# Five stages of a two-batch layer stack written as one stage, with a chain of steps for each batch

### What is the reference?

```
x = x + tanh(g_xattn[2]) * L2_xattn(layernorm(x), ctx)            # 16 heads of width 8, keys from ctx
x = x + tanh(g_ffn[2])   * L2_ffn(layernorm(x))                   # round to fp8, one 128x128 product
a = relu(mha(n, n, n, causal) @ Wo1 + bo1)                        # n = layernorm(x), keys from n itself
c = relu(mha(ctx, ctx, layernorm(n + a)) @ Wo2 + bo2)             # keys from ctx
c = layernorm(c + c)
f = layernorm(c + relu(c @ Wf + bf))
x = x + tanh(g_xattn[3]) * f
h = float_quantize(relu(layernorm(x) @ w1.T + b1))
x = x + tanh(g_ffn[3]) * float_quantize(h @ quantized(w2).T + quantized(b2))
```

### What does the change do?

The last five stages become one, `chain`. Every step becomes a function of the attention's number and the batch, with semaphores for each batch, and each engine gets one list of calls for all of it, in which steps of the two batches from different stages stand side by side. A table, `HOME`, gives each step its banks of PSUM. ScalarE makes all copies of the strips, of the strips with maxima and of the sums; VectorE keeps the reductions, the low parts, the rounding, the division and the norms. The rounding, the product and the last layer are done for one batch at a time. The calls of `keep_warm` are placed anew.

```diff
-        third = attention(c, 2, "Q")
-        product = fp8_product(c)
-        own = attention(c, 3, "Q", own_keys=True, causal=True, finish="relu_add")
-        fourth = attention(c, 4, "P", finish="relu_twice")
-        last = last_layer(c, out)
+        rest = chain(c, out)
...
+HOME = {
+    "raw": ((1, 7), (7, 2), (1, 7),),
+    "queries": ((1, 7), (7, 7), (1, 7),),
+    "strips": ((1, 7), (1, 7), (1, 1),),
+    "scores1": (((1, 2), (1, 2)), ((1, 2), (1, 2)), ((1, 2), (4, 5)),),
+    "scores0": (((3, 4), (5, 6)), ((6, 7), (3, 7)), ((3, 4), (1, 2)),),
+    "maxima": ((3, 1), (1, 7), (7, 6),),
...
+def chain(c, out):
...
+        both = lambda n: [sem(f"{n}{b}") for b in range(B)]
+        halves = lambda n: [both(f"{n}_{k}_") for k in range(2)]
+        at = lambda step, a, b: HOME[step][a - 2][b]
+        bank = lambda step, a, b: c.bank[at(step, a, b)]
...
+    idle = c.bank[0]
...
+    @run.tensor
+    def _(pe):
...
+        def scores(a, b, n):
+            pe.wait_ge(qs_done[b], a - 1)
+            if a == 3:
+                pe.wait_ge(ks_done[b], 1)
+            banks, Ks = pair(f"scores{n}", a, b), c.Ks[a - 1]
+            if a == 3:
+                seed(banks, 0)
+            for g in range(4):
+                for k in range(2):
+                    rows = strip(2 * n + k)
+                    last = pe.matmul(banks[:, k, toks(g)], Qs[b][rows, g, :], Ks[rows, g, toks(b)],
+                                     start=a != 3, stop=True, skip_group_check=a == 3)
+            last.then_inc(s_full[n][b], 1)
...
+        def turn(a, b):
+            pe.wait_ge(o_taken[b], a - 1)
+            for g in range(4):
+                last = pe.transpose(bank("turn", a, b)[:, toks(g)], OS[b][:, toks(g)], c.ident)
+            last.then_inc(t_full[b], 1)
...
+        turn(3, 0)
+        sums(3, 1, 0)
+        turn_back(3, 0)
+        sums(3, 1, 1)
+        result(3, 0)
+        keep_warm(c, pe, 1, idle)
+        turn(3, 1)
+        raw(4, 0)
+        keep_warm(c, pe, 1, idle)
+        queries(4, 0)
+        turn_back(3, 1)
+        keep_warm(c, pe, 1, idle)
+        result(3, 1)
+        keep_warm(c, pe, 2, idle)
+        strips(4, 0)
+        raw(4, 1)
+        keep_warm(c, pe, 3, idle)
+        queries(4, 1)
+        scores(4, 0, 1)
+        scores(4, 0, 0)
+        keep_warm(c, pe, 3, idle)
+        strips(4, 1)
+        keep_warm(c, pe, 3, idle)
+        maxima(4, 0)
+        scores(4, 1, 0)
+        keep_warm(c, pe, 1, idle)
+        weights(4, 0, 0)
+        scores(4, 1, 1)
+        pe.wait_ge(max_done[0][1], 3)
+        weights(4, 0, 1)
+        keep_warm(c, pe, 1, idle)
+        sums(4, 0, 0)
+        maxima(4, 1)
+        sums(4, 0, 1)
+        weights(4, 1, 0)
+        weights(4, 1, 1)
+        turn(4, 0)
+        sums(4, 1, 0)
+        turn_back(4, 0)
+        sums(4, 1, 1)
+        result(4, 0)
...
+    @run.scalar
+    def _(act):
...
+        def maxima(a, b):
+            act.wait_ge(nm_full[b], a - 1)
+            s.copy(Qn[b][:, :, :].rearrange("p g q -> p (g q)"), bank("maxima", a, b)).then_inc(qn_done[b], 1)
...
+        def sums(a, b):
+            act.wait_ge(o_full[b], 2 * (a - 1))
+            s.copy(OS[b][:, :], bank("sums", a, b)).then_inc(o_taken[b], 1)
...
+        maxima(4, 0)
+        exps(4, 0, 0)
+        exps(4, 0, 1)
+        maxima(4, 1)
+        sums(4, 0)
+        exps(4, 1, 0)
+        exps(4, 1, 1)
+        turned_back(4, 0)
+        sums(4, 1)
+        turned_back(4, 1)
...
+    @run.vector
+    def _(dve):
...
+        normalise(3, 0)
+        finish(3, 0)
+        entry(4, 0)
+        normalise(3, 1)
+        whole_queries(0)
+        lows(4, 0)
+        finish(3, 1)
+        entry(4, 1)
+        whole_queries(1)
+        maxima(4, 0, 1)
+        lows(4, 1)
+        maxima(4, 0, 0)
+        maxima(4, 1, 0)
+        maxima(4, 1, 1)
...
```

More of the change, by code:

```diff
@@ L81, in sb, with beside, passed @@
         return tile
+    def beside(self, region):
+        at = [self.c.regions[region][0]]
+        def sb(what, shape, dt=F32):
+            tile = self.c.nc.alloc_sbuf_tensor_at(f"{self.name}_{what}", shape, dt, offset=at[0])
+            at[0] += -(-width(shape[1:]) * BYTES.get(dt, 4) // 32) * 32
+            assert at[0] <= self.c.regions[region][1], (self.name, what)
+            return tile
+        return sb
+    def passed(self, eng):
+        eng.wait_ge(self.c.cleared, self.index)
     def enter(self, eng):
@@ L284, in _ @@
                 routed.on_sync(sp)
[L285 to L289, removed]
+                rest.on_sync(sp)
             @block.gpsimd
@@ L297, in _ @@
                 routed.on_gpsimd(pool)
[L298 to L302, removed]
+                rest.on_gpsimd(pool)
             @block.tensor
@@ L310, in _ @@
                 routed.on_tensor(pe)
[L311 to L315, removed]
+                rest.on_tensor(pe)
             @block.scalar
@@ L323, in _ @@
                 routed.on_scalar(act)
[L324 to L328, removed]
+                rest.on_scalar(act)
             @block.vector
@@ L336, in _ @@
                 routed.on_vector(dve)
[L337 to L341, removed]
+                rest.on_vector(dve)
         with nc.Block() as block:
@@ L1907, in experts1 @@
     return run
-def fp8_product(c):
+HOME = {
[5 more added lines that the diff above has]
+    "maxima": ((3, 1), (1, 7), (7, 6),),
+    "weights0": (((6, 7), (1, 2)), ((5, 6), (2, 3)), ((6, 7), (1, 2)),),
+    "weights1": (((4, 5), (4, 5)), ((4, 5), (4, 5)), ((1, 2), (3, 4)),),
+    "sums": ((6, 2), (1, 2), (7, 1),),
+    "turn": ((1, 1), (1, 7), (7, 1),),
+    "result": ((1, 1), (1, 7), (7, 1),),
+    "rounded": ((7, 1),),
+    "product": ((7, 1),),
+    "values": (None, (1, 4),),
+    "keys": (None, (2, 3),),
+    "key_strips": (None, (7, 3),),
+    "normal": ((7, 7),),
+    "first": ((7, 7),),
+    "first_back": ((7, 7),),
+    "normal_last": ((7, 7),),
+    "hidden0": ((7, 6),),
+    "hidden1": ((1, 7),),
+    "second": ((1, 7),),
+}
@@ L1912, in fp8_product @@
+def chain(c, out):
     nc = c.nc
-    with stage(c, c.name("fp8"), "P") as st:
+    with stage(c, c.name("chain"), "Q") as st:
         sem, sb, run = st.sem, st.sb, Programs()
[L1915 to L1942, removed]
-            for b in range(B):
[L1944 to L1950, removed]
-            for b in range(B):
[L1952 to L2002, removed]
@@ new lines, in chain, with pair @@
+        later = st.beside("P")
+        both = lambda n: [sem(f"{n}{b}") for b in range(B)]
+        halves = lambda n: [both(f"{n}_{k}_") for k in range(2)]
+        at = lambda step, a, b: HOME[step][a - 2][b]
+        bank = lambda step, a, b: c.bank[at(step, a, b)]
+        def pair(step, a, b):
+            low, high = at(step, a, b)
+            return c.P[:, low:high + 1:high - low, :]
+        T = [sb(f"q_strips{b}", [128, 4, 4, 4, DK], F32R) for b in range(B)]
+        Qs = [sb(f"Qs{b}", [128, 4, 128], F32R) for b in range(B)]
@@ new lines, in chain @@
+        Qn = [sb(f"Qn{b}", [128, 4, 128], F32R) for b in range(B)]
+        PrT = [[sb(f"PrT{b}{j}", [128, 4, 128]) for j in range(4)] for b in range(B)]
+        OS = [sb(f"OS{b}", [128, 512]) for b in range(B)]
+        rec = [sb(f"rec{b}", [128, H]) for b in range(B)]
+        ON, ONT = ([sb(f"{n}{b}", [128, 128]) for b in range(B)] for n in ("ON", "ONT"))
+        stats, mv, ve = sb("stats", [128, B, 6]), sb("mv", [128, B, 2]), sb("ve", [128, B])
+        stat_done, var_done, eps_done, rooted = both("stat"), both("var"), both("eps"), both("rooted")
@@ new lines, in chain @@
+        raw_turned, lt_done, q_full, q_whole, q_high, q_low, z_full, qs_done = (
+            both(n) for n in ("raw_turned", "lt_done", "q_full", "q_whole", "q_high", "q_low", "z_full", "qs_done"))
+        zeroed, nm_full, qn_done, o_full, o_taken, t_full, rec_done, on_done, ont_full, ont_done, out_full, out_taken = (
+            both(n) for n in ("zeroed", "nm_full", "qn_done", "o_full", "o_taken", "t_full", "rec_done", "on_done",
+                              "ont_full", "ont_done", "out_full", "out_taken"))
@@ new lines, in chain @@
+        s_full, max_done, w_full, exp_done = (halves(n) for n in ("s_full", "max_done", "w_full", "exp_done"))
+    Tk = [later(f"k_strips{b}", [128, 4, 4, 4, DK], F32R) for b in range(B)]
+    whole, t_out = ([later(f"{n}{b}", [128, D]) for b in range(B)] for n in ("whole", "t_out"))
+    xq, qT, y8, yb = (later(n, [128, B, D], BF16) for n in ("xq", "qT", "y8", "yb"))
+    work = later("work", [128, B, 5, D])
+    gated_row, gated_xn, fT = later("gated_row", [128, 2, D]), later("gated_xn", [128, B, D]), later("fT", [128, NTOK])
@@ new lines, in chain @@
+    hq, y = later("hq", [128, HC, NTOK], F8), later("y", [128, B, D], F16)
+    k_full, k_high, k_low, ks_full, ks_done, v_full, v_done, kept, cleared_strips = (
+        both(n) for n in ("k_full", "k_high", "k_low", "ks_full", "ks_done", "v_full", "v_done", "kept", "k_zeroed"))
+    e_sum = both("e_sum")
```

(237 more changed lines are left out.)

386 lines of the change are left out of this document (added).

### What did one profiled run look like?

One profiled execution on the slowest core, in us unless ns is written; L12 is line 12 of the kernel. 1 busy time (PEld: TensorE's weight loads), 2 busy tenths in 40 slices (PEclk: granted clock), 3 DMA queues, 4 the chain that ended last, 5 costly groups with the idle time before them and its releaser, 6 DMA issues.

```text
span 221.4 us, 4445 instructions; the slowest of 8 cores (219.5 to 221.4 us)
## 1 busy us (share of the span) xinstructions
PE 204.3 (92%) x1703; PEld 150.7 (68%) x1721; DVE 126.4 (57%) x400; ACT 86.3 (39%) x233; POOL 55.0 (25%) x85
## 2 busy tenths in 40 slices
PE   0799979899999999999999999999999999999992
PEld 0677668699999667649978866764476655675451
DVE  1269993578855666457486245547565166627433
ACT  2029995472324324413442312440344523261110
POOL 1200439587894100021020010002330002001510
PEclk9999999999999999999999999999999999999999
DMA  6999999500000069850000000000000000000000
GB/s 190 273 282 303 346 324 342 183 0 3 1 1 3 0 207 349 252 192 0 0 4 1 3 0 0 3 0 3 0 0 0 3 3 0 0 3 0 1 0 24
DMA packets 3908, 18.27 MB, mean 83 GB/s; under 512 B 816, under 2 KB 1200, under 8 KB 3248
## 3 DMA queue, kind: packets, MB, share of 16 engines
q1 hardware_dynamic: 3744, 16.88, 24.4%
q0 software_dynamic: 144, 1.11, 1.6%
HBM read 17.86 MB, written 0.13 MB: 81 GB/s over the span
## 4 chain that ended last, share of the span: by engine, by line
PE 74%; DVE 12%; POOL 5%; issue 4%; DMA 2%; ACT 1%; POOLq 0%; DVEq 0%; ACTq 0%
PE P L385 13%; PE P L1307 6%; PE P L1054 5%; PE P L1299 4%; PE P L1278 4%; PE P L1259 4%; PE P L1039 3%; PE P L1041 3%; PE P L1040 3%; PE P L675 3%; POOL experts_ew_low L357 2%; PE P L697 2%; PE P L685 2%; PE P L1784 2%; PE P L1806 2%
## 5 line engine op out<-in xcount | busy, mean ns | idle before, releaser
L385 PE MATMUL P<-zeros 128*128 128x512 bf16 x205 | 54.1, 380 | 0.8 <-ACT attn_Qs L1433 0.2
L385 PEld LDWEIGHTS P<-zeros 128*128 128x128 bf16 x221 | 20.6, 100 | 15.3
L1500 DVE TENSOR_REDUCE attn_q_strips<-P 128x8 fp32r<-128x1024 f32 x16 | 19.6, 1225 | 6.1 <-PE P L1278 5.9
L1440 ACT ACTIVATE attn_PrT<-P 128x512 f32<-128x512 f32 x32 | 17.1, 597 | 10.4 <-PE P L1299 10.3
L486 POOL TENSOR_TENSOR rstd<-attn_ve,minus_half 128x1 f32<-128x1 f32 x8 | 4.6, 577 | 59.1 <-DVE attn_ve L478 59.1
L1095 ACT ACTIVATE experts_gelu<-P 128x256 f32<-128x256 f32 (+1 forms) x24 | 9.0, 383 | 14.8 <-PE P L1041 10.8
L357 POOL TENSOR_TENSOR experts_ew_low<-ew,experts_ew_high 128x704 fp32r<-128x704 f32 x8 | 14.1, 1760 | 0.6
L1039 PE MATMUL P<-experts_x_high,experts_ew_high 128*128 128x256 f32 (+1 forms) x48 | 14.1, 293 | 0.0
L486 POOL TENSOR_TENSOR rstd<-attn_in_ve,minus_half 128x1 f32<-128x1 f32 x8 | 4.4, 551 | 38.7 <-DVE attn_in_ve L478 38.5
L1307 PE MATMUL P<-attn_PrT,V 128*9 128x128 f32 x256 | 13.6, 273 | 0.0
L1041 PE MATMUL P<-experts_x_low,experts_ew_high 128*128 128x256 f32 (+1 forms) x48 | 13.5, 282 | 0.0
(11 more groups left out here) (296 smaller groups left out, 421.8 us busy)
## 6 DMA issues: line engine op xcount, KB each, us to landing
ew<-in_ew SPq DMA_DIRECT2D x8, 544.0 KB, 23.6
ew<-in_ew SPq DMA_DIRECT2D x1, 4096.0 KB, 16.4
pack_router<-in_router SPq DMA_DIRECT2D x1, 1360.0 KB, 27.1
router_pack_expert_bias<-in_expert_bias SPq DMA_DIRECT2D x1, 1280.0 KB, 19.8
pack_ones<-in_ones POOLq DMA_DIRECT2D x1, 1088.0 KB, 13.2
pack_attention<-in_attention SPq DMA_DIRECT2D x1, 1024.0 KB, 19.0
pack_rows<-in_rows SPq DMA_DIRECT2D x1, 861.0 KB, 11.2
pack_last<-in_last SPq DMA_DIRECT2D x1, 576.0 KB, 27.8
```

The costliest lines, as they stand in the source:

```text
L385: pe.matmul(bank, c.warm[:, 0:128], c.warm[:, :], start=True, stop=True)
L1440: s.activation(PrT[b][j][:, :, :].rearrange("p g q -> p (g q)"), pair[j // 2][:, j % 2, :], ACT.Exp).then_inc(exp_done, 1)
L1500: v.tensor_reduce(T[b][:, :, 2 * n:2 * n + 2, 3, 0].rearrange("p g j -> p j g"), pair[n].rearrange("p j (g k) -> p j g k", g=4), AX.X, ALU ...
```

### How fast was the old version?

| | before |
|---|---|
| times of 3 runs | 223.88, 241.7, 241.7 us |
| profiled execution | 224.16 us |
| its span, slowest core (core 4) | 221.4 us |
| spans of the 8 cores | 219.5 to 221.4 us |
| busy: TensorE, VectorE, ScalarE, GpSimd | 204.3, 126.4, 86.3, 55.0 us |
| products of `keep_warm` (205) | 54.1 us of TensorE's time |
| granted clock of TensorE, slowest core | 0.999 |
| chain of waits, by engine | PE 74%, DVE 12%, POOL 5%, issue 4%, ACT 1% |

### Did it help?

Change in run time: -3.2%.

| | before | after |
|---|---|---|
| undisturbed times | 223.47, 223.88 us | 215.95, 216.21, 216.48, 217.34 us |
| ratio, 95% interval | | 0.9679 (0.9621 to 0.9737) |
| profiled execution; its span, slowest core | 224.16; 221.4 us | 220.4; 218.6 us (core 4) |
| fillers (products of `keep_warm`) in the last five parts, by the source | 151 | 79 |
| VectorE, ScalarE busy in the last five parts | 48.5, 29.6 us | 43.6, 35.6 us |

What follows compares the result with a forecast made beforehand. The order, two batches going through each stage together, was taken to bound 89.0 us; 18 us of attention waits plus 5 made 23, less 12 given back left 11 saved: 224 less 11 is 213 us, between 204 and 221.

Steps and rivals of the forecast that it cites:

- 11 us were forecast: Whole kernel: 11 us saved, from 224 to 213 us, after 12 us of the 23 are given back.
- Two batches going together through each stage wait for each other: 129.4 to 218.4 us of the slowest core, 89.0 us: each stage waits for both batches, and this order bounds the stretch.
- One batch alone needs 15.7 us of an attention's 21.5: Fourth attention: one batch's chain sums to 15.7 us, so some 6 us of each attention are waits, 18 us for three.
- the forecast's sum: Fourth attention, one batch from input to output: first scores 4.0 us, later steps, and about 3.0 from turn to output; 15.7 us.
- The second attention is like the fourth: Second attention: counted with the fourth's some 6 us of waits, as one of three attentions that make 18 us.
- The third attention is like the fourth: Third attention: counted with the fourth's some 6 us of waits, as one of three attentions that make 18 us.
- The product and the last layer shed 5 us: Fp8 product and last layer (14.9 us): might shed 5 us more, an estimate, since half-width operations don't take half the time.
- 12 of 23 us are lost to collisions: Last five parts: 12 us given back for the trailing batch, colliding queues, about 7 us of copies to ScalarE, rounding run twice.
- The second batch trails by 4 us: Both batches' chains: the second batch must trail the first by some 4 us, part of why not all gain comes through.
- The clock stays if the fillers left cover the gaps: TensorE: granted clock stays at 0.99 if the fillers left still cover its gaps.
- The forecast's rival: TensorE's single queue stalls one batch behind the other, its clock falls, whole gain goes: about 226 us; chance of slower 0.09.

### Why was the prediction right in direction and too large?

The kernel became faster by 7.2 us (ratio 0.968), where 11 us were forecast. The main cause of the gain is that batch 0 goes on into the next part while batch 1 still finishes the one before. With the batches put in step at the borders again, the copies and half-width steps kept and TensorE's waits filled with products whose result nothing reads (fillers), the kernel took 225.2 us against the changed kernel's 216.5 and the old one's 224.0, and three parts went back to their old lengths: the fp8 product 7.3 us (7.3 before, 6.7 changed), the fourth attention 21.7 (21.5, 19.0), the last layer 15.1 (15.1, 12.2). Those three are 6.2 us, of which 1.0 is paid back in the second attention: it took 20.5 us in step and 21.5 in the changed kernel, where VectorE does batch 0's rounding ahead of batch 1's last step. That the order in step costs nothing of its own in the three parts is argued from their old lengths and not shown. The third attention's share isn't settled: in step it took 26.3 us, more than the 23.5 of the old kernel, probably since its order of calls was made for batches that come apart. Fewer fillers by themselves are not the gain, as the run in step had 110 of them against the old kernel's 151.

- *Two batches going together through each stage wait for each other.* Right, and supported by that run.
- *One batch alone needs 15.7 us of an attention's 21.5, so each of three attentions has 6 us of waits, 18 us in all.* This is the step that failed. The second, third and fourth attention gave -0.4, 1.3 and 2.5 us, some 3.5 in all, where 6 of the 18 would have been left even if all of the 12 us that the forecast allowed for collisions had been lost in them. Between its input and its output batch 0 took 17.7, 24.0 and 19.0 us in them. In the fourth, the only one that was priced, these are 4.5 us to the first scores (4.0 in the forecast's sum, which was read from batch 1's input to batch 0's scores; from batch 0's own input it was 5.0 in the old kernel), 3.3 for the scores and two reductions (3.1), 2.3 to the exponentials (1.7), 2.1 for these (2.4), 2.4 to the turn (1.5) and 4.4 from the turn to the output (3.0). So 2.3 of the 3.3 us that were missing lie in the last two terms, where batch 1's weights and sums stand among batch 0's steps in TensorE's one queue: there batch 0's turn back began 0.8 us and its result 0.6 us after their inputs were ready.
- *The second attention is like the fourth.* It is not. It has no border ahead of it where one batch could gain a lead: both inputs come within 0.6 us, and its later batch took 0.4 us longer than before.
- *The third attention is like the fourth.* It is not. It also makes its own keys and values and puts a causal mask into the banks, 16 products. TensorE was busy for 14.8 of 15.1 us in its middle, only 0.8 of it with fillers, so there a lead has little to fill; in the old kernel, too, it held 16 fillers where the second and the fourth attention held 37 each. With the mask's products left out it took 19.3 us instead of 22.2 on a core that kept its clock there; with 2.6 us of TensorE's time taken away it took 20.7.
- *The product and the last layer shed 5 us because half-width steps are shorter.* They shed 3.5 us (0.6 and 2.9), but not for that reason: with the same half-width steps and the batches in step they took 7.3 and 15.1 us, as before. Splitting by itself gave nothing. The overlap that it allows gave the last layer's 2.9 us, and the product's 0.6 cost the second attention 1.0.
- *12 of 23 us are lost to collisions.* Near 16 of the 23 did not come. Handing the copies to ScalarE was counted among the losses; with six of them, 4.2 of some 7 us, back on VectorE the time was 216.5 us, the same.
- *The second batch trails by 4 us.* Right: 3.0 to 4.9 us at the borders.
- *The clock stays if the fillers left cover the gaps.* Right in the changed kernel, 0.991 to 1.000 in the profile, with 79 fillers in place of 151. The forecast's rival was that one batch stalls behind the other in TensorE's queue and the clock falls in the gaps, so that the whole gain goes. The stalls came, as told above, but the clock held. A falling clock was near: in step without further fillers the clock was 0.925 to 0.961 and the time 232.8 to 234.4 us, 7.6 us or more above the same order with its waits filled; and the old kernel with half of its fillers went to 230.8 us.

The Trainium skill's page "Perfetto Trace Analysis", in "Optimization Strategy", says that where a kernel has several regimes with different most-contended engines, interleaving the regimes can help. The runs agree in part: the fourth attention and the last layer, in which TensorE's waits held 37 fillers each before the change, gained 2.5 and 2.9 us, and the third attention with 16 gained 1.3; but the second attention, with 37 as well, gained nothing.

### What carries over to other kernels?

Where two independent halves of the work pass through a row of stages, price the overlap for each stage from its own rows. Here a stage in which one engine was already full gave 1.3 us, one that both halves enter together gave none, and splitting steps paid only through the overlap that it allows. Before such a reorder, list what each engine does by itself in each stage for both halves, as the fullest one is a floor; and look for the steps of the second half that will stand in its queue between the last steps of the first. Whatever takes work off TensorE has to be read with the granted clock of each core beside it, and by stages, since one core whose clock falls hides the gain of the others.

### What did the runs show of the hardware?

Less work did not make the whole faster. With 4.3 us of products left out, the changed kernel took 217.4 and 217.7 us against 216.5, as the granted clock of four cores fell to 0.968; on one of them TensorE was busy for 4.3 of the 5 us from 160 to 165 us, where the clock began to fall (0.90), and for all of the next 5, where it was 0.50. The old kernel lost its clock, too (0.921 to 0.943), when half of its fillers were left out.

The Trainium skill's page "TensorE: Matmul & The Clock Gate", in "What's actually happening", says that the throttled state is the default and activity releases it, with 1.2 GHz as the lower level. The traces agree: 0.50 was read in stretches behind waits of TensorE, and 31 fillers in four such waits brought the cores' clocks, 0.925 to 0.961 without them, to 1.000 in the profile.
